# Type one-hots moved behind the merge onto VectorE, a clear moved to ScalarE, and two products issued a round early

**Profile.** One profiled execution on the slowest core, in us unless ns is written; L12 is line 12 of the kernel. 1 busy time (PEld: TensorE's weight loads), 2 busy tenths in 40 slices (PEclk: granted clock), 3 DMA queues, 4 the chain that ended last, 5 costly groups with the idle time before them and its releaser, 6 DMA issues.

```text
span 4170.3 us, 87203 instructions
## 1 busy us (share of the span) xinstructions
PE 3144.0 (75%) x21401; PEld 2109.5 (51%) x21402; DVE 3060.6 (73%) x10760; ACT 1257.9 (30%) x1960; POOL 1728.4 (41%) x1760
## 2 busy tenths in 40 slices
PE   5986888888888888888888853656666666599993
PEld 4764655565565556555655633224444444355551
DVE  2468877777777777777777776789999999633335
ACT  2640111111111111111111110339888889500005
POOL 3015777777777777777777754000000000000000
PEclk9997888878888888888888876669999999899996
DMA  5342433333333333333333320002222222455431
GB/s 140 122 167 81 114 111 112 112 113 111 111 112 111 113 111 112 111 111 111 112 112 111 112 55 19 0 1 116 116 116 110 114 115 111 175 216 216 189 136 31
DMA packets 169391, 465.50 MB, mean 112 GB/s; under 512 B 57047, under 2 KB 90323, under 8 KB 167074
## 3 DMA queue, kind: packets, MB, share of 16 engines
q0 software_dynamic: 82336, 223.26, 18.8%
q1 hardware_dynamic: 80734, 236.21, 14.8%
q10 hardware_dynamic: 6116, 4.21, 0.5%
HBM read 335.87 MB, written 130.13 MB: 112 GB/s over the span
## 4 chain that ended last, share of the span: by engine, by line
POOL 33%; PE 24%; DVE 21%; issue 15%; ACT 2%; DMA 2%; DVEq 1%; ACTq 1%; SPq 1%; POOLq 0%
POOL arena L627 33%; PE psum L1266 11%; DVE arena L1940 10%; PE psum L1251 3%; DVE work L1936 3%; PE psum L986 2%; PE psum L1054 1%; PE psum L990 1%; PE psum L1204 1%; ACT work L697 1%; PE psum L998 1%; PE psum L1102 1%; DVE work L1608 1%; DVEq L389 1%; DVE acc L1633 1%
## 5 line engine op out<-in xcount | busy, mean ns | idle before, releaser
L627 POOL DMA_INDIRECT arena<-kvtab,work x1664 | 1597.2, 960 | 741.2 <-issue 505.1
L697 ACT ACTIVATE work<-psum 128x784 f16<-128x784 f32 (+4 forms) x986 | 709.4, 735 | 526.4 <-PE psum L1043 326.9
L1054 PE MATMUL psum<-Qsplit,work 128*128 x5028 | 682.6, 251 | 148.4 <-DVE work L1648 84.4
L1102 PE MATMUL psum<-work 128*128 128x136 f32 x3360 | 719.9, 348 | 37.7 <-DVE acc L1633 21.9
L1251 PE MATMUL psum<-arena,work 128*128 128x392 f16 x2400 | 513.8, 346 | 277.0 <-DVE arena L1940 192.7
L1054 PEld LDWEIGHTS psum<-Qsplit,work 128*128 128x128 bf16 x5028 | 496.9, 99 | 340.3 <-issue 203.0
L1102 PEld LDWEIGHTS psum<-work 128*128 128x128 f32 x3360 | 553.1, 231 | 144.7 <-DVE acc L1633 109.9
L1940 DVE TENSOR_SCALAR arena<-arena,keyslot 128x392 f16<-128x392 f16 x2400 | 580.5, 315 | 0.0
L1251 PEld LDWEIGHTS psum<-arena,work 128*128 128x128 f16 x2400 | 319.6, 144 | 471.0 <-issue 452.1
L1633 DVE TENSOR_TENSOR acc<-psum,acc 128x136 f32 x1680 | 486.7, 290 | 92.0 <-PE psum L1102 56.5
L1648 DVE TENSOR_TENSOR work<-arena,psum 128x512 f32<-128x512 f32 x416 | 274.9, 680 | 346.9 <-DMA arena<-kvtab,work 325.2
(11 more groups left out here) (340 smaller groups left out, 2490.4 us busy)
## 6 DMA issues: line engine op xcount, KB each, us to landing
adj_d<-work SPq DMA_DIRECT2D x112, 784.0 KB, 3.3
work<-adj_d SPq DMA_DIRECT2D x8, 5488.0 KB, 16.2
arena<-adj_d SPq DMA_DIRECT2D x8, 5488.0 KB, 15.7
arena<-kvtab,work POOLq DMA_INDIRECT x1664
kvtab<-work SPq DMA_DIRECT2D x49, 512.0 KB, 2.6
list_d<-work SPq DMA_DIRECT2D x420, 4.5 KB
work<-reset_d SPq DMA_DIRECT2D x104, 64.0 KB
work<-rec_d SPq DMA_DIRECT2D x105, 56.0 KB
```

The costliest lines, as they stand in the source:

```text
L627: return pool.indirect_dma_start(to, None, table, bass.IndirectOffsetOnAxis(ap=idx, axis=0))
L697: return act.activation(to, of, ACT.Copy, **kw)
L1054: last = mm(bank[Q_BANK[q]][:, j * P:(j + 1) * P], hotT[:, t * P:(t + 1) * P], Qsplit[:, bass.ds(regs[t] * (3 * P) + part * P, P)], start= ...
L1102: mm(bank[5 + t % RING // 2][:, t % 2 * 256:t % 2 * 256 + SUMW], hot_step((u + 1) % 2, t), rows3[:, t, 0:SUMW], start=True, stop=True).the ...
```

**Old kernel.**

| | before |
|---|---|
| median of three runs | 4167.89 us (4166.89 to 4170.52) |
| profiled execution, its own time | 4172.1 us |
| its span | 4170.3 us |
| PE busy, share of the span | 3144.0 us, 75% |
| DVE busy | 3060.6 us, 73% |
| ACT busy | 1257.9 us, 30% |
| POOL busy | 1728.4 us, 41% |
| merge, in the trace | about 2516 to 2608 us |
| node part, in the trace | 2608 to about 2765 us |

**Reference program.**

```python
h = jax.nn.gelu(aggr, approximate=False)
trans_all = jnp.einsum('no,top->tnp', h, Wa) + ba[:, None, :]   # three types
trans = trans_all[node_type, rng]
a = jax.nn.sigmoid(skip)[node_type][:, None]
res = trans * a + node_inp * (1.0 - a)
mu = res.mean(-1, keepdims=True)
var = ((res - mu) ** 2).mean(-1, keepdims=True)
normed = (res - mu) * jax.lax.rsqrt(var + 1e-05)
return normed * ln_g[node_type] + ln_b[node_type]
```

**Change tried.** The one-hots of the types are made by VectorE between the second and the third of its seven `aggregate` steps, where before GpSimd made them as soon as the node types were loaded. GpSimd's `keep_part` steps now wait for `keep_made`, which VectorE signals at the end of the merge. `acc2` is cleared by ScalarE with a copy scaled by zero, no longer by a VectorE memset. On PE, the first two products of group i+1 are issued ahead of `make_gains(i)`, and `make_gains(0)` moves from ahead of group 0's products to behind those of group 1's first two blocks.

```diff
@@ gpsimd
-            pool.wait_ge(sem("types_loaded"), 16)
-            then(g_.memset(types2_i[:, N:NPAD], 0))
-            g_.tensor_scalar(onehot9, types2_i, tcol, None, ALU.is_equal).then_inc(sem("types_hot"), 1)
+            pool.wait_ge(sem("keep_made"), 1)
             for i in range(NR):
                 keep_part(i)
@@ scalar
             copy_list(ROUNDS, 0)
+            act.wait_ge(sem("msg_ready"), 4 * ROUNDS + 1)
+            copy(acc2, iota_f[:, 0:1].to_broadcast([P, A3 - A2]), scale=0.0)
@@ tensor
             turn_h(0)
+            transform(0, range(0, 2))
             pe.wait_ge(sem("types_hot"), 1)
-            make_gains(0)
             for i in range(NR):
-                transform(i, range(0, 2))
                 if i + 1 < NR:
                     turn_h(i + 1)
                 transform(i, range(2, 5))
                 if i >= 2:
                     turn_x1(i - 2)
                 transform(i, range(5, EC))
-                if 0 < i:
-                    make_gains(i)
+                if i + 1 < NR:
+                    transform(i + 1, range(0, 2))
+                make_gains(i)
@@ vector
             add_sums(ROUNDS, range(STEPS), load_regs(DVE_, blk_slot[SLOTS - 1], NB - 1))
-            then(v.memset(acc2, 0.0))
             dve.wait_ge(sem("list_loaded"), 256)
@@ vector
             for i in range(NR):
                 aggregate(i)
+                if i == 1:
+                    dve.wait_ge(sem("types_loaded"), 16)
+                    then(v.memset(types2_i[:, N:NPAD], 0))
+                    v.tensor_scalar(onehot9, types2_i, tcol, None, ALU.is_equal).then_inc(sem("types_hot"), 1)
```

**After the run.** Run time went down by 0.69%.

The changed kernel takes 4141.42 us (median of five runs, 4137.38 to 4151.49) beside 4170.31 us for the kernel before (five runs, 4166.89 to 4171.99). The ratio is 0.9931 with a 95% interval of 0.9918 to 0.9944, so it is faster by about 29 us (24 to 34). The two profiled executions lie further apart (spans 4170.3 and 4135.6 us): the untouched edge rounds differ from run to run, and the list of partial sums landed at 2461.7 us in one and at 2453.1 us in the other. So the stages are compared by their own lengths. Each is read from the start of an instruction in the trace.

What follows compares the result with a forecast made beforehand. The prediction took VectorE to bound the merge, and VectorE and TensorE to take turns in the node slots. Its terms, 17.5 + 16 - 2.5 - 1.5 = 29.5 us less, gave 4138 us, range 4130 to 4152 us.

Steps and rivals of the forecast that it cites:

- The merge: Merge: without GpSimd's 16.16 us one-hot beside it, VectorE gets back 15.4 us and about 2 us more from the keep steps.
- VectorE's own one-hot: Type one-hot on VectorE: 3.5 us, or near 7; about 2.6 us fits the wait for ScalarE, 1 to 4 us remain.
- the keep steps fall where VectorE waits for ScalarE: Behind the merge: the moved GpSimd keep steps run while VectorE waits for ScalarE; no cost was counted for them.
- The slots: Node slots: gains no longer wait some 4 us for each slot's end; 3.3 us less at five boundaries, 16 us.
- the slot should fall to VectorE's own work: Node slots: with two products ready ahead and gains under 2 us, only VectorE's work remains, some 3.3 us less.
- Less once its long idle time is gone: TensorE in the slots: needs 13.84 us a slot at granted clock 0.77, and less without its long idle time.
- The late first gains: Slot 1: first gains come behind all products of group 0 and two of group 1, and may cost 1.5 us.
- The clear: Before the merge: the clear is off the path, as VectorE waited 1.8 us for the list behind it; zero.

**Why the prediction was right in sum, and where a step of it was off.**

The forecast was 29.5 us less, 4138 us in a range of 4130 to 4152 us; measured were 29 us less and 4141.42 us. The main cause of the result is that GpSimd's type one-hot no longer holds VectorE up in the merge: with the one-hots and the keep steps moved alone the kernel was 16.1 us faster. The second cause is that TensorE makes two products of a node slot ahead of the gains: with TensorE's order changed alone the kernel was 12.5 us faster.

1. **The merge, forecast 17.5 us less: right.** The merge went from 92.3 to 74.5 us. Before, a VectorE one-hot of about 0.3 us lasted 16.27 us beside GpSimd's 16.16 us instruction, and the keep steps stretched two more to 1.77 and 1.51 us. These rows come to 18.5 us beyond the usual 0.34 us an instruction (the forecast had 15.4 and about 2 for them), of which 17.8 us came back. With one-hots and keep steps moved alone, the merge took 74.3 us and the kernel 4151.83 us instead of 4167.90 (ratio 0.9963, 0.9951 to 0.9974). That it is the engine and not the place was shown by giving GpSimd the one-hots back behind the merge: there a VectorE addition of two arrays in SBUF took 14.93 us instead of 1.15, and the combining of the sums 40.7 us instead of 28.3. In the kernel before, GpSimd's keep steps had run in the merge too, and beside them the additions with one input in PSUM kept their 0.29 us while a one-hot stretched to 1.77 us. The Trainium skill states this split in "SBUF — State Buffer", section "Who interferes with whom": GpSimd and VectorE share a port pair, held for a whole instruction, and VectorE needs it in its two-port modes, and for two SBUF inputs against a GpSimd instruction that reads SBUF, but not with at most one SBUF input outside those modes. The traces agree: the one-hot, which has one SBUF input, took 16.27 us (that it ran in a two-port mode no row shows), the addition of two SBUF inputs 14.93 us, and the PSUM addition kept its 0.29 us, measured beside a keep step only.

2. **VectorE's own one-hot, forecast at 3.5 to 7 us with 1 to 4 us uncovered, 2.5 us in the sum: the duration was right, the uncovered part came out smaller.** The one-hot took 3.47 us, of which 2.74 us fell into a wait for ScalarE, so 0.7 us of it were added. The combining of the sums still grew by 1.7 us, as the first addition beside the keep steps took 2.15 us instead of 1.15. That 1.0 us the forecast had at nothing: it had said that the keep steps fall where VectorE waits for ScalarE, and they outlast that wait. That 1.7 us lies within 1 to 4 us is luck.

3. **The slots, forecast 3.3 us less at each of five boundaries, 16 us: the mechanism was right, its size was not.** The wait of the gains for the end of a slot did go from 4.17 to 0.47 us. But the five slots went from 97.5 to 85.6 us together (from second to seventh set of gains), 11.9 us or 2.4 us each; in the run with TensorE's order changed alone they took 83.2 us, 14.3 us less. The step that failed is that "the slot should fall to VectorE's own work". Of the changed kernel's five it did so in one, of 15.71 us at a granted clock of 0.84: TensorE began that slot at 1.2 GHz and rose to 2.4 GHz 5.1 us into it. The others had a granted clock of 0.66 to 0.71 and took 17.2 to 17.7 us: TensorE fell to its lower level of 1.2 GHz, where a block's products cost it 2.01 us and a turn of seven blocks between two products 1.55 us. VectorE takes 1.68 and 2.01 us a block by turns, so the products alone would hardly hold it up; it waited 0.2 us for one product and 1.6 us for the one behind the turn. With TensorE's order changed alone the slots gained 12.1 us of 138.0 (ratio 0.9970, 0.9959 to 0.9981). With the bias product left out, and so less for TensorE to do, the slots of the changed kernel went from about 17.1 to 15.7 us each, one of them at a granted clock of 0.72; so it was TensorE's time, not a chain on VectorE, that kept back the rest.

4. **"Less once its long idle time is gone" was the wrong reading of the clock.** The forecast took the 4.17 us idle ahead of the gains for the cause of the low clock, which was 0.67 to 0.77 on average over a slot. Without that idle the granted clock of four of the five slots was 0.66 to 0.71. In three of them TensorE fell back to 1.2 GHz within about 3.5 us of the start of the gains, and no idle stretch of it ahead of that was above 1.03 us; most were 0.5 to 0.9 us, at one block after another. That the gaps are the cause is not shown either: in the first slot of the changed kernel TensorE was busy for 14.07 of 14.10 us, without a gap, and the granted clock stayed at 0.50. The Trainium skill states in "TensorE: Matmul & The Clock Gate", section "What's actually happening", that the throttled state is the default and activity releases it. The trace agrees with the first half, as the first slot's products ran at 1.2 GHz behind 15.44 us of idle; it differs on the second in that slot, where 14.07 us of matmuls in a row did not bring the higher level. With the one-hots and keep steps moved alone, the same products rose to 2.4 GHz 5.6 us after they began. What decides the level here stays open.

5. **The late first gains, forecast 1.5 us more: right.** From the first select to the second set of gains the changed kernel takes 30.8 us, the kernel before 29.0 us. The first gains now stand behind nine blocks of products and take 1.70 us at 1.2 GHz, and VectorE waits 2.26 us for them in slot 1, where it had not waited for gains before.

6. **The clear, forecast at nothing: right.** The stretch from the landed list to the merge took 54.24 us before and 54.21 us after; VectorE waits longer for the same transfer.

The stages add up to 26.1 us (17.8 - 1.7 + 10.0). The slots came out 4.5 us short of the forecast (10.0 instead of 14.5 with the late gains), and 0.8 us less for the one-hots and 0.3 us more from the merge made up for a part of that. The median is 29 us lower, within its interval of 24 to 34 us. The two parts by themselves gave 16.1 and 12.5 us, 28.6 us together, and with the order alone changed the slots gained 12.1 us and not 10.0. What else differs lies in parts that no edit touches: the start of the merge varies from 2506.9 to 2516.0 us between profiled runs. That the sum came out within 0.5 us is therefore luck in part, as its term for the slots was too large.

**What to carry to other kernels.**

A long GpSimd instruction beside a stage that VectorE bounds is priced by what VectorE does meanwhile: here a GpSimd instruction of 16.16 us stretched one VectorE instruction by 15.9 us, while the same work on VectorE costs 3.47 us, most of it in a wait. Look in the timeline for a VectorE instruction whose duration is that of a GpSimd one beside it.

When a wait between two engines is removed, take the next limit at the clock that the rows show under load, not at the higher level, and add up everything the engine does in a slot: here 2.01 us a block and 1.55 us a turn at 1.2 GHz, not the 1.2 and 0.94 us of the other level. Seven blocks, two turns and 1.6 us of gains come to 18.8 us at 1.2 GHz, an estimate from these rows, beside 15.4 us of VectorE's own work; a slot that is partly at either level lies between.

**What the runs showed of the hardware that was not expected.**

The same operation on the same data, 9 x 6272 int32 to bf16, took 16.16 us on GpSimd (in two kernels) and 3.47 us on VectorE, a factor of 4.7. A GpSimd instruction of 16.16 us stretched a VectorE addition with two SBUF inputs to 14.93 us, so such a stretch is not confined to the one-hots. And TensorE's granted clock went down in slots in which it was busy for 15.0 of 17.5 us (0.71) and was higher in one in which it was busy for 10.7 of 15.7 us (0.85), and it was 0.50 where TensorE was busy for 14.07 of 14.10 us: its busy time is itself longer at the low level, so the busy share of a stretch does not tell the clock.
